# Attention and spectral filter on one core: more unread matmuls at a wait and among the border products

## The edit

`unread(20)` at the wait for the exponential becomes `unread(32)`. Among the 14 wide border products one unread matmul is put behind the 4th and the 11th. Among the 49 narrow ones two are put ahead of every seventh, from the first on. That makes 2 + 14 = 16. Three more come behind `khat(0, 0)`, ahead of the wait for `v_g`.

```diff
@@ -730,7 +730,7 @@
             def kernel_and_borders():
 
 
-                unread(20)
+                unread(32)
                 pe.wait_ge(s["a_ex"], 1)
                 mm(A[0:NK, 64:64 + B], MISC[0:NK, M_ONES:M_ONES + NK], ML[:, ML_K, :], True, True)\
                     .then_inc(s["p_sum"], 1)
@@ -747,8 +747,12 @@
                 for i in range(2 * NZ):
                     ins = mm(bank(5)[0:CH, i * 2 * B:(i + 1) * 2 * B],
                              GAMR[:, i * CH:(i + 1) * CH], K3[:], True, True)
+                    if i % NZ == 3:
+                        unread(1)
                 ins.then_inc(s["p_g"], 1)
                 for i in range(NK):
+                    if i % NZ == 0:
+                        unread(2)
                     ins = mm(bank(4)[0:NK, i * B:(i + 1) * B], GAM3R[:, i * NK:(i + 1) * NK],
                              K3[:, 0:B], True, True)
                 ins.then_inc(s["p_g"], 1)
@@ -756,6 +760,7 @@
             def first():
                 kernel_and_borders()
                 khat(0, 0)
+                unread(3)
                 pe.wait_ge(s["v_g"], 3)
                 v3(0)
                 vt(0)
```

## The program it belongs to

```
x1 = x + conv1x1(softmax(q k^T / sqrt(c)) v, wp)        q, k, v = conv1x1(group_norm(x))
xf     = fftshift(fft2(x1));  mag = |xf| averaged over the channels
params = relu(mag[7x7 centre] @ w1 + b1) @ w2 + b2       three numbers an image
kern   = 7x7 anisotropic Gaussian of params, divided by its sum + 1e-8
filt   = kern convolved (zero padding) with real and imaginary part of xf
out    = real(ifft2(ifftshift(wr @ filt))) + x1
```

## Baseline

| | us |
|---|---|
| median of 3 runs | 446.27 (445.42 to 446.78) |
| the profiled execution | 448.21 |
| its span, first to last instruction | 446.4 |
| TensorE busy | 422.3 (95%), mean granted clock 0.961 |
| DVE / ACT / POOL busy | 308.1 / 245.8 / 224.6 |
| chain that ended last | PE 87%, DVE 6%, ACT 4%, POOL 1% |

### Its profile

One profiled execution on the slowest core, in us unless ns is written; L12 is line 12 of the kernel. 1 busy time (PEld: TensorE's weight loads), 2 busy tenths in 40 slices (PEclk: granted clock), 3 DMA queues, 4 the chain that ended last, 5 costly groups with the idle time before them and its releaser, 6 DMA issues.

```text
span 446.4 us, 7085 instructions
## 1 busy us (share of the span) xinstructions
PE 422.3 (95%) x2300; PEld 350.4 (79%) x2300; DVE 308.1 (69%) x573; ACT 245.8 (55%) x444; POOL 224.6 (50%) x181
## 2 busy tenths in 40 slices
PE   4869999999999999999999999999988799999995
PEld 3447788888888888888888888888857588888884
DVE  3669699768849976884987688488443434477765
ACT  1467676656747666674776667476523014255451
POOL 0077557636815763681576368167321214467562
PEclk9999999999999999999999999999999855699999
DMA  4900610100010010001001000100055000111212
GB/s 119 358 0 2 220 71 1 47 0 0 0 47 0 0 47 0 0 0 47 0 0 47 0 0 0 48 1 0 2 185 138 0 1 0 47 48 47 95 47 94
DMA packets 6350, 19.66 MB, mean 44 GB/s; under 512 B 1664, under 2 KB 2304, under 8 KB 5856
## 3 DMA queue, kind: packets, MB, share of 16 engines
q1 hardware_dynamic: 4240, 12.53, 7.7%
q0 software_dynamic: 800, 6.29, 4.3%
q10 hardware_dynamic: 1296, 0.66, 0.5%
HBM read 15.28 MB, written 4.19 MB: 44 GB/s over the span
## 4 chain that ended last, share of the span: by engine, by line
PE 87%; DVE 6%; ACT 4%; POOL 1%; DMA 1%; issue 1%; POOLq 0%; ACTq 0%
PE PS L394 66%; PE PS L467 11%; PE PS L521 7%; PE PS L512 2%; DVE ETL L1100 1%; DVE NMX L1085 1%; ACT E L833 1%; PE PS L543 1%; DMA MISC<-in_misc 1%; ACT ETH L842 1%; POOL E L1444 0%; POOL ML L1516 0%; DVE XTL L1105 0%; ACT KH L827 0%; ACT QH L827 0%
## 5 line engine op out<-in xcount | busy, mean ns | idle before, releaser
L1444 POOL TENSOR_TENSOR E<-E,RI 128x1024 f32<-128x1024 f32 x64 | 124.7, 1949 | 110.8 <-DVE RI L1090 110.8
L1085 DVE TENSOR_REDUCE NMX<-PS 128x1 f32<-128x1024 f32 x64 | 77.9, 1217 | 34.9 <-PE PS L394 34.4
L833 ACT ACTIVATE E<-PS,NMX 128x1024 f32<-128x1024 f32 x64 | 71.5, 1117 | 36.7 <-DVE NMX L1085 36.5
L842 ACT ACTIVATE ETH<-PS 128x512 fp32r<-128x512 f32 x128 | 69.6, 597 | 34.5 <-PE PS L467 34.1
L1100 DVE TENSOR_TENSOR ETL<-PS,ETH 128x512 fp32r<-128x512 f32 x128 | 82.0, 682 | 8.5 <-ACT ETH L842 7.6
L467 PE MATMUL PS<-MISC,E 128*128 128x128 f32 x512 | 67.3, 274 | 3.7 <-POOL E L1444 2.7
L467 PEld LDWEIGHTS PS<-MISC,E 128*128 128x128 f32 x512 | 58.6, 140 | 14.9 <-POOL E L1444 5.9
L394 PE MATMUL PS<-ETH,VH 128*128 128x512 f32 x128 | 54.5, 426 | 0.4 <-DVE ETL L1100 0.4
L394 PE MATMUL PS<-ETH,VL 128*128 128x512 f32 x128 | 50.4, 394 | 0.0
L394 PE MATMUL PS<-ETL,VH 128*128 128x512 f32 x128 | 50.1, 391 | 0.0
L394 PE MATMUL PS<-KH,QH 128*128 128x512 f32 x128 | 41.5, 405 | 2.1 <-ACT E L833 1.2
(11 more groups left out here) (187 smaller groups left out, 777.7 us busy)
## 6 DMA issues: line engine op xcount, KB each, us to landing
XTF<-in_xt SPq DMA_DIRECT2D x8, 512.0 KB, 3.2
X<-in_x SPq DMA_DIRECT2D x7, 512.0 KB, 7.6
out<-X SPq DMA_DIRECT2D x7, 512.0 KB, 2.6
ANH<-in_anah POOLq DMA_DIRECT2D x1, 1320.0 KB, 6.7
ANL<-in_anal POOLq DMA_DIRECT2D x1, 1320.0 KB, 9.0
ETH<-in_synh POOLq DMA_DIRECT2D x1, 1264.0 KB, 5.7
ETH<-in_gam POOLq DMA_DIRECT2D x1, 900.4 KB, 7.8
ETL<-in_synl POOLq DMA_DIRECT2D x1, 752.0 KB, 7.0
```

What stands on the lines that cost most here:

```text
L833: act.activation(E[:, (t % 4) * N:(t % 4 + 1) * N], s_bank(t), ACT.Exp, bias=NMX[:, t % 2:t % 2 + 1], accum_out=RS[:, t % 4:t % 4 + 1]).th ...
L842: act.activation(et[:, h, 4 * k:4 * k + 4, i * P:(i + 1) * P], bank(ET_BANK + k).rearrange("p (j n) -> p j n", j=4), ACT.Copy).then_inc(s[ ...
L1085: dve.tensor_reduce(NMX[:, t % 2:t % 2 + 1], s_bank(t), AX.X, ALU.max, negate=True)\
L1444: TT(e, e, RI[:, t % 4:t % 4 + 1].broadcast_to([P, N]), ALU.mult)\
```

## A guess before measuring

TensorE sets the end and runs about 34 us at half clock after a 2.85 us wait. Terms -1.15 + 1.5 - 0.3 - 1.45 - 6.07 - 1.95 = -9.4 us gave 437.8 us, range 436.0 to 453.0.

## Timing with the edit

| | median us | from | to | executions |
|---|---|---|---|---|
| before | 445.85 | 445.38 | 446.78 | 4 |
| changed | 438.88 | 438.63 | 453.99 | 4 |

The account below looks back on a forecast made before the run.

Parts of the forecast that it names:

- 12 more unread, one every 0.239 us: At the wait for the exponential: covered by the vector chain, cost 0, at worst 0.2 us.
- to the first product: From the exponential to the first border product: 1.15 us less at full clock, first product at about 354.5.
- 63 products with 16 unread, 3 behind `khat`: Border products: 3.2 us faster, against 3.8 for unread matmuls and 0.9 for weight changes; net +1.5; the three cost 0.
- `vt` with `khat(0, 1)` behind it: First stage behind `v3(0)`: from 3.74 us to 2.1 plus 0.2 for the wait on V3, 1.45 us off.
- `z` to `rt`: From `z(0, 0)` to the transposes of `rt`: 13.49 us becomes 7.42 at full clock, 6.07 off.
- `rt` to `rt`: From the first `rt` transposes to the next: 10.50 us becomes 8.55 at full clock, 1.95 off.
- The step that I hedged: Choice of base time: 438.8 us from the profiled execution, 436.9 from the timed median; the middle, 437.8, was taken.
- a kept clock: Forecast case: full granted clock from 345 us to the end of the last step, 437.8 us; chance 0.55.
- The stretch from 21.90: Trace stretch 21.90 to 26.80, TensorE busy 1.67 of 4.90 us at full clock: cited as evidence against rival A.
- Rival A: Clock falls inside the border stretch, wide products being the sparsest piece: +6.0 us, 452.3 us (449 to 455); chance 0.30.
- Rival B: Clock holds over the borders, falls in the first stage (`v3`, `vt`, wait for VT): 445.3 us; chance 0.08.
- Rival C: Clock falls and the unread matmuls bring it back, down for some 5.4 us: 440.5 us; chance 0.05.

Follow-up runs that it names:

- only32: The kernel before with only 32 unread matmuls in place of 20 at the exponential, none among the products or behind `khat(0, 0)`: median 439.35 us, ratio 0.991.
- even13: The change with 13 evenly spread unread matmuls among the products in place of 16, 3 at K's wait, 2 behind `rt(1)`: median 439.61 us, ratio 0.993.
- back16: The kernel before with 16 unread matmuls behind `khat(0, 0)`: median 443.89 us, ratio 0.996 (0.991 to 1.001).
- even13bare: `even13` without the 3 unread matmuls behind `khat(0, 0)` and the 2 behind `rt(1)`: 446.9 to 448.1 us, all six.
- spread: The change without its twelve more unread matmuls at the exponential (20 as before): 450.25 to 450.99 us four times, 455.27 and 455.75.
- again: The changed kernel run again without edits: 439.62, 446.54, 447.29, 447.29, 453.55, 454.14 us; an execution of 447.29 us was traced.
- waits: Unread matmuls only at waits (32 at the exponential, 3 at K, 3 behind `khat(0, 0)`, 2 behind `rt(1)`), none among products: median 440.46 us.
- wide2: The change without the 14 unread matmuls among the narrow products: median 445.63 us, ratio 0.995 (0.990 to 1.001).
- even9: `even13` with 9 unread matmuls among the products (4 wide, 5 narrow): 442.0 to 443.5 us four times, 449.3 and 449.5.

## Looking back

### Why the prediction was right, and where it was not

The mechanism was right: with the wait filled the clock can hold up to the second layer, and where it holds, each term came as forecast. That the median of the first four executions landed 1.1 us from the forecast of 437.8 also took luck, for the clock holds in only half of the executions.

**The sum.** It was made for an execution that keeps its clock: 448.21 - 9.4 = 438.8. The one traced takes 438.74. Term by term, against the kernel before:

| step | forecast | measured |
|---|---|---|
| 12 more unread, one every 0.239 us | 0 | 0: the sum follows at 352.66, 0.06 after the exponential |
| to the first product | -1.15 | -1.02 (354.58 - 344.88 = 9.70, was 355.67 - 344.95 = 10.72) |
| 63 products with 16 unread, 3 behind `khat` | +1.5 | +1.28 (first product to `v3` 9.25, was 7.97); TensorE still waits 0.25 for DVE ahead of `v3` |
| `v3` | -0.3 | -0.30 (0.39) |
| `vt` with `khat(0, 1)` behind it | -1.45 | -1.41 (2.33) |
| VT to `z(0, 0)` | 0 | -0.01 (1.48) |
| `z` to `rt` | -6.07 | -5.98 (7.51) |
| `rt` to `rt` | -1.95 | -1.95 (8.55) |
| sum | -9.4 | -9.4 (span 446.4 to 436.9: -9.5) |

The price of the insertions was a little high: 0.239 for each unread matmul and 0.9 for the changes of weights make 0.295 each, measured 0.26. The step that I hedged, the middle between the profiled execution and the median, was needless: the executions that kept the clock centre on 439.3, and the number for the profiled one was the right base.

**Whether the clock holds.** I gave 0.55 to a kept clock; it was kept in 8 of 16. The stretch from 21.90 in the earlier trace rows was no safe witness: in the very execution that took 438.74 us the clock is down for a while right behind the same stretch.

```profile
27.60:30.90 3.30, 3.30 (x12) 0.51 0.00 0
```

The traces of `only32`, `even13` and `back16` have the same short fall between 27 and 31 us, and the other ten, the kernel before among them, have a clock of 1.00 there, though the instructions up to that point are the same in all. One trace could not show that. It cost nothing: the row of 32 starts at 344.88, where the 20 started at 344.95.

Rival A named the place (the wide products with two unread) and the time: from the profiled execution 448.21 + 6.0 = 454.2, measured 453.5 to 454.2. As I wrote it, from the median, it was 452.3, which is 1.7 too low, and the whole heap lies above my range's end of 453.0. A's narrow products and 14 unread took 10.96 us (356.39 to 367.35), against 11.3.

**What I missed.** I treated an execution as either good or bad. The fall can be followed by a return in `z(0, 0)` or one image later, and these make 447 and 454 us. The kernel before has the same lot: its executions under 443 us have a mean clock of 0.973 and more, those over 446 of 0.966 and less. Its times spread over 8.3 us, far more than the 0.3% that I took as the smallest difference, and three executions at 446 could not show it. Rival B, a fall only in the first stage, did not occur in a trace of the changed kernel, but it is what the trace of `even13bare` shows, and all its six executions lose the clock. The three unread matmuls that I costed at nothing seem to be what keeps it away. Rival C, a return by the 16 themselves: they stood at half clock for 11 us in the execution of 453.99 us and did not lift it; in one piece, in `back16`, they do.

**The gain's source.** `only32` shows that the twelve carry the change. The 16 cost 4.2 us at full clock. Where they hold it, they save the short fall of `only32`, 10 us at half clock, which is worth about as much. Where they don't, most of them run at half clock, 0.5 us each. On the mean the change is worth nothing; `only32` (439.9) and `even13` (440.0) are 5 us, about 1%, under the kernel before in their jobs, and nothing tried was better than these two on the mean. `even13` has the lower highest time (442.5 against 444.3), `only32` is the simpler.

### What to carry to other kernels

Where filler work is to hold TensorE's clock, put it first where the engine waits anyway: at the 2.85 us wait, and at the 0.89 us one behind the products, it was free, and without it the clock was lost in every execution (`spread` without the twelve, `even13bare` with nothing behind the products). Inside a chain of tiny products each filler costs its full pace (0.26 us here); put in enough of it, evenly spread (13 lost the clock in 3 of 12 executions, 9 in all six), or leave it out, and price both ends, for where it fails it runs at half clock. When a clock is at stake, run the kernel a dozen times and look at all times with their mean clock: a median of three or four is a draw from the heaps.

### What the runs showed of the hardware

- A TensorE that is busy throughout can stay at 1.2 GHz: in the traced `spread` it was busy for 34.00 of 34.00 us at 0.50, `z(0, 0)` included, while in the traced `again` the clock came back during the same `z(0, 0)`, at 377.7. In `back16` it came back while 16 matmuls of 128 x 128 x 512 ran back to back. The Trainium skill, "TensorE: Matmul & The Clock Gate", section "What's actually happening", has activity as what releases the throttle; `back16` agrees, and the traced `spread` shows that being busy alone does not do it each time. What makes the difference was not isolated.
- The pace of small products follows the clock: 112-column weights 0.18 us apart at 1.2 GHz, 0.10 at 2.4 (1.39 us for 14 in `only32`). The same page, section "LDWEIGHTS (loading the stationary operand)", gives a load as its columns divided by 1.2 in ns and names no clock; for 112 columns that is 93 ns, an estimate. If the loads set the pace, the trace agrees at 2.4 GHz only.
- In `only32` and `waits` the time around the span is 1.8 to 3.1 us, and up to 2.9 in `spread`, `wide2` and `even9`, where it is 1.8 to 1.9 in the kernel before. So the span of the traced `only32` (436.0) is the shortest of the traced ones, and its time (438.87) is not. Why is open.
- Neither the fall nor the return of the clock comes at the same point of the program from one execution to the next: the traced falls of the changed kernel are at 355.5 and 357.3, and one execution has none; the returns are at 393.1 and 377.7. The inputs are the same, and the last job has all three lengths on one chip.
